# Waits on the instructions, and semaphores for VectorE's drains, in a 2048-step recurrence

**Trace summary.** One profiled execution on the slowest core, in us unless ns is written; L12 is line 12 of the kernel. 1 busy time (PEld: TensorE's weight loads), 2 busy tenths in 40 slices (PEclk: granted clock), 3 DMA queues, 4 the chain that ended last, 5 costly groups with the idle time before them and its releaser, 6 DMA issues.

```text
span 4703.5 us, 204941 instructions; the slowest of 8 cores (4687.3 to 4703.5 us)
## 1 busy us (share of the span) xinstructions
PE 4166.0 (89%) x79334; PEld 2548.7 (54%) x79334; DVE 3116.5 (66%) x16681; ACT 1368.3 (29%) x2306; POOL 823.1 (18%) x1264
## 2 busy tenths in 40 slices
PE   5757777799998989898999999999999999989896
PEld 1234454565555555565656565656565656555554
DVE  1358877767677767676677677767767677767760
ACT  1042046441414141414233241414141414121213
POOL 1211013221203030202121111112121212010202
PEclk9879999999999999999999999999999999999998
DMA  7323347523231314141323222232222232313135
GB/s 216 112 68 123 114 146 199 141 63 90 75 100 66 110 55 121 43 121 54 108 68 97 78 84 92 74 101 66 81 86 83 81 90 70 97 59 108 52 114 162
DMA packets 227371, 454.81 MB, mean 97 GB/s; under 512 B 55664, under 2 KB 56304, under 8 KB 223280
## 3 DMA queue, kind: packets, MB, share of 16 engines
q1 hardware_dynamic: 221312, 416.14, 29.0%
q0 software_dynamic: 5104, 25.55, 1.9%
HBM read 407.56 MB, written 33.55 MB: 94 GB/s over the span
## 4 chain that ended last, share of the span: by engine, by line
PE 67%; DVE 14%; issue 7%; DVEq 3%; ACT 1%; ACTq 1%; DMA 0%; POOL 0%; POOLq 0%; SPq 0%
PE ps_sc L1015 42%; PE ps_f L1117 10%; PE ps_p L1142 10%; DVE s_tp L762 7%; DVE uv_st L765 4%; DVEq L763 2%; PE ps_f L1041 2%; DVE h L715 2%; PE ps_f L1122 1%; PE ps_sc L1171 1%; ACTq L866 0%; DVEq L755 0%; DVEq L769 0%; DVE s_cst L758 0%; PE ps_f L1129 0%
## 5 line engine op out<-in xcount | busy, mean ns | idle before, releaser
L1015 PE MATMUL ps_sc<-wrT,uv_st 128*2 128x256 bf16 x65504 | 2190.9, 273 | 270.7 <-DVE uv_st L765 215.7
L1015 PEld LDWEIGHTS ps_sc<-wrT,uv_st 128*2 128x2 bf16 x65504 | 1418.0, 84 | 1082.3 <-issue 882.1
L762 DVE STREAM_TRANSPOSE s_tp<-ps_sc 128x160 f32<-128x160 f32 x4094 | 1262.1, 308 | 543.2 <-PE ps_sc L1015 538.7
L765 DVE TENSOR_TENSOR_SCAN uv_st<-s_tp,s_cst 128x10 bf16<-128x10 f32 x8188 | 1067.6, 172 | 320.3 <-issue 24.6
L1117 PE MATMUL ps_f<-actT,wring 128*128 128x256 bf16 x4096 | 586.2, 274 | 0.5
L1142 PE MATMUL ps_p<-wring,h 128*128 128x512 bf16 x2048 | 525.2, 381 | 1.2 <-DMA wring<-wqpr_h 1.0
L754 DVE TENSOR_TENSOR ps_sc<-uv_st,ps_sc 128x32 f32<-128x32 bf16 x2047 | 399.8, 195 | 183.9 <-issue 12.3
L954 ACT ACTIVATE h<-ps_f,bfc_fm,vecs 128x256 bf16<-128x256 f32 x512 | 288.7, 564 | 786.3 <-PE ps_f L1122 786.0
L758 DVE TENSOR_TENSOR s_cst<-ps_sc,uv_st 128x32 f32<-128x32 f32 x2047 | 393.2, 192 | 161.5 <-issue 10.8
L1117 PEld LDWEIGHTS ps_f<-actT,wring 128*128 128x128 bf16 x4096 | 364.4, 98 | 148.8 <-issue 110.8
L1171 PE MATMUL ps_sc<-wrT,wgT 128*128 128x192 bf16 x3066 | 340.1, 247 | 91.9 <-DVE s_cst L758 87.1
(11 more groups left out here) (184 smaller groups left out, 2305.7 us busy)
## 6 DMA issues: line engine op xcount, KB each, us to landing
wring<-wqfc_h SPq DMA_DIRECT2D x512, 256.0 KB, 2.7
wring<-wqpr_h SPq DMA_DIRECT2D x512, 256.0 KB, 2.7
h<-W_fc SPq DMA_DIRECT2D x64, 512.0 KB, 3.8
h<-W_proj SPq DMA_DIRECT2D x64, 512.0 KB, 3.9
wmodf<-wmod POOLq DMA_DIRECT2D x24, 1024.0 KB, 7.3
xg<-x SPq DMA_DIRECT2D x32, 512.0 KB, 5.8
x<-x SPq DMA_DIRECT2D x32, 512.0 KB, 6.9
out<-x SPq DMA_DIRECT2D x32, 512.0 KB, 2.9
```

What stands on the lines that cost most here:

```text
L762: ve.transpose(s_tp[:, 16 + 32 * k0:16 + 32 * k1], ps_sc[:, o + 32 * k0:o + 32 * k1])
L765: ve.tensor_tensor_scan(uv_st[:, cur + 16 * g + 2 * k0:cur + 16 * g + 2 * k1], s_tp[:, g + 32 * k0:g + 32 * k1 - 15:16], s_cst[:, 16 * g + ...
L1015: mm = te.matmul(ps_sc[32 * j:32 * j + 2, o:o + 256], uv_st[:, yk:yk + 17:16], wrT[:, k * D + 256 * j:k * D + 256 * (j + 1)], start=(k == ...
```

**Starting point.**

| quantity | value |
|---|---|
| time, median of 3 | 4711.02 us (4710.23 to 4723.77) |
| the profiled execution's span, slowest core | 4703.5 us |
| spans of all cores | 4687.3 to 4703.5 us |
| TensorE busy | 4166.0 us (89%) |
| VectorE busy | 3116.5 us (66%) |
| ScalarE busy | 1368.3 us (29%) |
| chain that ended last | TensorE 67%, VectorE 14%, issue 7%, DVEq 3% |
| VectorE operations, 1500 to 2000 us | 1956 |
| granted TensorE clock, 1500 to 2000 us | 0.99 |

**Reference program.**

```python
def step(h, inp):
    x_t, z_t = inp
    pred_x = h @ Wr.T + br
    error = x_t - pred_x
    h_new = decay_factor * h + one_minus * (z_t * error)
    return (h_new, h_new)
_, ys = jax.lax.scan(step, h0, (x_t_first, z_t_first))      # 2048 steps, D = 1024
...
mod = (_silu(L0_c) @ L0_wmod).reshape(L0_c.shape[0], 6, 1, -1)
...
h = _layernorm(x, axis=-1) * (1 + ca) + sa
x = x + ga * _L0_attn_ref(h, ...)        # z = sigmoid(h Wg), the scan, layer norm, Wo
h = _layernorm(x, axis=-1) * (1 + cb) + sb
x = x + gb * _L0_ffn_ref(h, ...)         # 8-bit weights and LoRA, 1024 -> 4096, gelu, -> 1024
```

**Modification.** Separate wait instructions ahead of TensorE's and VectorE's operations go, and the operations carry the waits themselves. In VectorE's step the four drains go as well: the multiply and the two transposes increment new semaphores (`s_dp`, `s_tr`), on which the add and the first scan behind each transpose wait, and the multiply waits on `s_y`, which the second part's scans increment. The order of VectorE's operations stays.

```diff
--- before.py
+++ after.py
@@ -415,6 +415,7 @@
     mxc = h3[:, 4096:4352].bitcast(F32)
 
     s_nh, s_cs, s_ya, s_y, s_mm = S("s_nh"), S("s_cs"), S("s_ya"), S("s_y"), S("s_mm")
+    s_dp, s_tr = S("s_dp"), S("s_tr")
     s_gx = [S(f"s_gx{i}") for i in range(NB)]
     s_gs, s_gm, s_gn, s_gt, s_ge = S("s_gs"), S("s_gm"), S("s_gn"), S("s_gt"), S("s_ge")
     s_zmm, s_zev, s_u, s_uv = S("s_zmm"), S("s_zev"), S("s_u"), S("s_uv")
@@ -751,22 +752,28 @@
 
         prev, cur, o = slot(t - 1), slot(t), 512 * (t % 2)
         dp = 512 * ((t + 1) % 2) + 448
-        ve.tensor_tensor(ps_sc[:, dp + 32:dp + 64], uv_st[:, prev:prev + 32], ps_sc[:, dp:dp + 32], op=ALU.mult)
-        ve.drain()
+        ve.tensor_tensor(ps_sc[:, dp + 32:dp + 64], uv_st[:, prev:prev + 32], ps_sc[:, dp:dp + 32],
+                         op=ALU.mult)._wait_ge(s_y, 2 * t).then_inc(s_dp, 1)
         if t % 128 == 0:
             ve.wait_ge(s_uv, KC * (t // 128 + 1))
         ve.tensor_tensor(s_cst[:], ps_sc[:, dp + 32:dp + 64], uv_st[:, cur:cur + 32],
-                         op=ALU.add).then_inc(s_cs, 1)
-        ve.wait_ge(s_mm, t)
-        for k0, k1, sem in ((0, KA, s_ya), (KA, KC, s_y)):
-            ve.transpose(s_tp[:, 16 + 32 * k0:16 + 32 * k1], ps_sc[:, o + 32 * k0:o + 32 * k1])
-            ve.drain()
-            for g in range(2):
-                ve.tensor_tensor_scan(uv_st[:, cur + 16 * g + 2 * k0:cur + 16 * g + 2 * k1],
-                                      s_tp[:, g + 32 * k0:g + 32 * k1 - 15:16],
-                                      s_cst[:, 16 * g + 2 * k0:16 * g + 2 * k1],
-                                      0.0, ALU.mult, ALU.add).then_inc(sem, 1)
-        ve.drain()
+                         op=ALU.add)._wait_ge(s_dp, t).then_inc(s_cs, 1)
+        ve.transpose(s_tp[:, 16:16 + 32 * KA], ps_sc[:, o:o + 32 * KA])._wait_ge(s_mm, t).then_inc(s_tr, 1)
+        for g in range(2):
+            sa = ve.tensor_tensor_scan(uv_st[:, cur + 16 * g:cur + 16 * g + 2 * KA],
+                                       s_tp[:, g:g + 32 * KA - 15:16],
+                                       s_cst[:, 16 * g:16 * g + 2 * KA], 0.0, ALU.mult, ALU.add)
+            if g == 0:
+                sa._wait_ge(s_tr, 2 * t - 1)
+            sa.then_inc(s_ya, 1)
+        ve.transpose(s_tp[:, 16 + 32 * KA:16 + 32 * KC], ps_sc[:, o + 32 * KA:o + 32 * KC]).then_inc(s_tr, 1)
+        for g in range(2):
+            sb = ve.tensor_tensor_scan(uv_st[:, cur + 16 * g + 2 * KA:cur + 16 * g + 2 * KC],
+                                       s_tp[:, g + 32 * KA:g + 32 * KC - 15:16],
+                                       s_cst[:, 16 * g + 2 * KA:16 * g + 2 * KC], 0.0, ALU.mult, ALU.add)
+            if g == 0:
+                sb._wait_ge(s_tr, 2 * t)
+            sb.then_inc(s_y, 1)
 
     def main_vector(ve):
         ve.memset(s_tp[:], 0.0)
@@ -1006,15 +1013,15 @@
     def step_tensor(te, t):
         prev, o = slot(t - 1), 512 * (t % 2)
         for k in range(KC):
-            if k == 0:
-                te.wait_ge(s_ya, 2 * t)
-            if k == KA:
-                te.wait_ge(s_y, 2 * t)
             yk = prev + 2 * k + 1
             for j in range(4):
                 mm = te.matmul(ps_sc[32 * j:32 * j + 2, o:o + 256], uv_st[:, yk:yk + 17:16],
                                wrT[:, k * D + 256 * j:k * D + 256 * (j + 1)],
                                start=(k == 0), stop=(k == KC - 1), skip_group_check=True)
+                if k == 0 and j == 0:
+                    mm._wait_ge(s_ya, 2 * t)
+                if k == KA and j == 0:
+                    mm._wait_ge(s_y, 2 * t)
                 if k == KC - 1 and j == 3:
                     mm.then_inc(s_mm, 1)
```

**After the run.** The kernel now needs 6.5% less time.

The changed kernel is faster: the ratio of its time to the time before is 0.9347, with a 95% interval of 0.9316 to 0.9377. Two runs took 4402.45 and 4417.37 us, beside a median of 4717.4 us in four runs before (4710.23 to 4727.35); the forecast was 4605 us, with a range down to 4470.

A forecast was written before the change was run, and what follows sets the result against it. Bound by the recurrence loop of TensorE's matmuls, VectorE's first transpose and scans, and TensorE again: 0.03 + 0.00 + 0.03 = 0.06 us for 2047 steps, 123 us, cut to about 105, giving 4605 us, range 4470 to 4760.

The forecast's parts named there:

- the sum of the three hand-overs on the loop: TensorE's matmuls to VectorE's first transpose, scans and back: 0.06 us less for each of 2047 steps, 123 us.
- TensorE to transpose: From a step's matmuls to VectorE's first transpose: 0.03 us less with the wait on the transpose.
- transpose to scan, drain for semaphore: Between VectorE's first transpose and its scan: a self-raised semaphore counted as equal to the drain, 0.00 us.
- scan to matmul: From VectorE's scans to TensorE's matmuls, 0.14 us of issue: 0.03 us less without the separate wait instruction.
- Drain against semaphore: Transpose to scan: equal; feared 0.14 us against the drain's 0.07, adding 0.07 us a step, some 4850 us; slower 0.17.
- the other drains: Two further drains that go, behind the second part of the scans: off the loop, with no term in the sum.
- The second loop: Second scans to the matmuls 20 of 32 into a batch: 0.15 us left, two semaphore hand-overs in place of one.
- The limit behind full units: Behind a projection unit TensorE has little room, modelled end 1603.65 against next step at 1603.62; faster VectorE may gain nothing.
- the first steps: Start of the kernel: they wait for loads, one of two reasons to cut 123 us to about 105.

**Why the prediction was wrong.**

**What bounds the kernel** was named rightly for all but the first 128 of 2047 steps: the loop from TensorE's step matmuls through VectorE's first transpose and scans and back. The direction was right too. The size was not: 4605 us was forecast, with 4470 as the lowest, and the kernel took 4402.45 and 4417.37 us, some 300 us less than before where about 105 had been expected.

**The main cause of the gain is the carried waits on that loop.** With the three cross-engine waits carried by their operations and every drain kept, the kernel took 4489.57 and 4492.71 us, beside about 4709 before: some 218 of the 300 us. The semaphores in place of the drains, with the waits left separate, took 4575.78 and 4575.45 us, 134 us less than before. The two overlap, so the carried waits are worth 166 to 218 us and the drains 81 to 134, depending on which is counted first.

**The step that failed is the sum of the three hand-overs on the loop.** It had 0.03 us for the wait ahead of the transpose, 0.00 for drain against semaphore, and 0.03 for the wait ahead of the matmuls, 0.06 us in all. The experiments give each term, in steps that only this loop bounds, those where TensorE has filler or a short unit of other work in the gap (short-unit steps):

| term | predicted, us | measured, us | how |
|---|---|---|---|
| TensorE to transpose | 0.03 | 0.071 | that wait alone made separate again: 1.796 to 1.867 us |
| transpose to scan, drain for semaphore | 0.00 | 0.038 | drains alone put back: 1.796 to 1.834 us |
| scan to matmul | 0.03 | 0.088 | TensorE's two waits made separate again: 1.796 to 1.884 us |
| sum | 0.06 | 0.197 | the whole change: 1.995 to 1.796 us, 0.199 |

The traces show where that time stood. Before, there were 0.03 us, the wait's own 0.02 us and another 0.05 us between the modelled end of the matmuls and the transpose; with the wait carried, 0.02 us is left. From scan to matmul 0.14 us became 0.04. The prediction took off 0.03 us for each wait, where most of what stood around the wait instruction goes. The Trainium skill, Perfetto Trace Analysis, section "Per-instruction lifecycle: what the profiler-reported window actually captures", gives a mechanism: an instruction that carries a wait is decoded and pushed into a wait queue before its semaphore is there, while behind an instruction that only the sequencer handles the next is fetched and decoded when that one is done. The traces agree in direction, with 0.10 us less from scan to matmul; no run here shows the decoding by itself.

**Drain against semaphore** was taken as equal, and the fear was that a semaphore raised and awaited on the same engine costs 0.14 us. It costs less than the drain: from transpose to scan 0.02 us of issue instead of 0.07, and 0.038 us less a step. The Trainium skill, VectorE: DVE Perf Modes, section "The DRAIN you can't avoid", says of eight chained copies on VectorE that a semaphore after each costs nothing extra. Here an awaited one isn't quite free: the scan starts 0.02 us after the transpose has ended, while the second transpose, which waits for nothing of VectorE's, starts at 1502.81 us in the changed kernel, before the scans ahead of it end at 1502.89.

The prediction also put the other drains off the loop, and counted two of them where there are three: behind the multiply, behind the second transpose, and behind the second scans. Off this loop they are, but not in the first 128 steps.

**The second loop**, through the scans of the second part, which release the last 12 matmuls of a batch, was feared to be 0.15 us behind. It didn't take over: short-unit steps came down by 0.199 us, as much as the three hand-overs together (0.197).

**The limit behind full units** was seen, but given no number of its own. After the change, the steps whose gap holds a full unit of TensorE's other work (feed-forward, gate), about two thirds of all, take 1.951 us, 0.044 less than before, while short-unit steps gained 0.199. For the projection it is shown to be TensorE's own work: with each projection matmul cut from 512 to 384 columns its steps went to 1.80 us and the kernel to 4328.63. For the other full units it rests on this, that hand-overs made 0.07 to 0.09 us longer left their steps at 1.951 and 1.952 us. Had it not been for this limit, the undersized terms would have missed by still more.

**The irregular long steps** were put at nothing, and are a second part of the miss. The steps before took 2.046 us on the mean between 1000 and 4400 us, although most took 1.995; what the mean had over the commonest lengths fell from 0.051 to 0.009 us, some 70 us in all. The runs show two kinds:

- VectorE pauses where nothing was awaited, on average 42.6 / 139 = 0.31 us over the usual distance. These fell from 139 to 40 between 1000 and 4200 us (42.6 to 12.2 us in total). They go with the drains: 154 with only the waits carried, 25 with only the drains replaced.
- TensorE pauses, for 1 to 3.5 us in about one step of 120, and nothing in the trace is awaited. Steps over 2.7 us, most of them at or right behind such a pause, were 19 before, 19 with only the drains replaced and 18 with TensorE's two waits alone made separate again, and they cost some 27 to 32 us over steps of 1.95; there were 4 with the waits carried and the drains kept, and one in the changed kernel. So they go with TensorE's separate waits. Late first transposes (over 0.1 us later than usual behind the add) do so too: 142 before, 114 with the drains replaced, 60 with TensorE's two waits alone made separate again, 17 with the waits carried and the drains kept.

What makes either kind of pause was not tested.

**The first 128 steps** are a third part. VectorE has one more operation in each of them, and the chain of waits there runs almost wholly through VectorE. So the drains count and the hand-overs to TensorE hardly: these steps took 303 us before, 299 with the waits carried and the drains kept, 261 with the drains replaced and the waits separate, and 249 with both. The prediction took something off its gain for the first steps, since they wait for loads; in fact they gained 54 us, 0.42 us a step, the most of all.

**The whole**, from the traces of the slowest cores (4703.5 to 4400.9 us): after the first 298 steps (those begun by 1000 us in the kernel before) the commonest lengths account for about 170 us and the long steps for about 72; the first 298 steps gave 70, of which 54 in the first 128; and the first step began 9 us later. The forecast of about 105 us had terms for the first of these alone, and was too small there as well: its 0.06 us a step, cut for full units and first steps, stands beside 0.098 us.

**What to carry to other kernels.**

In a loop that bounces between two engines, count a separate wait instruction as its own time and most of the issue around it, and let the instruction that needs the semaphore carry it; one whose semaphore comes early, while earlier work is still queued, may stay. Before multiplying a gain by the number of steps, find for each kind of step what other work the engine has to do in the gap: the loop gained 0.20 us, but full steps only 0.044. Look for stretches that another engine bounds: here the drains were worth most in the first 128 steps, where VectorE alone set the pace. Compare the mean length of a step with its commonest length, since the difference is stall time that a change in the number or kind of instructions can give back.

**What the runs showed of the hardware.**

- A semaphore that VectorE raises and awaits itself is quicker than a drain: 0.02 us of issue from transpose to scan, beside 0.07.
- A separate wait instruction at the head of a batch of matmuls cost about 0.08 us a step (0.088 for both of TensorE's, less 0.01 for the second alone), the same instruction between its 20th and 21st matmul 0.01 us.
- VectorE's stream pauses by about 0.3 us over the usual now and then without a wait in the trace: once in 11 steps (139 in 1564) with four drains a step, once in 42 (40 in 1680) without them.
- With two separate waits a step in its stream TensorE stopped for 1 to 3.5 us about once in 120 steps (18 or 19 steps over 2.7 us); with the waits carried by its matmuls, in 1 to 4 steps.
